# A three-hop graph convolution on one core: second-hop terms loaded later, one left-side addition moved behind right sides, and unit 0 projected pass by pass

## The chip, the cores and the metric

The kernel runs on one core of one Trainium2 chip. The time is device microseconds of one execution. Three executions of the kernel before gave 972.18 us in the median (970.66 to 973.86).

## The reference

```
h = relu(layernorm(x))                       # x: 8 x 2048 x 128
y_k = adj^k @ h, k = 1..3                    # adj: 2048 x 2048, symmetric pattern
out = x + h @ W0 + sum_k y_k @ (W_k + W_(k+3))
```

Both adjacency matrices of the layer are the same one, so the seven weights collapse to four (one term without a hop, three with one, two and three hops). The hops are applied in nested form: the term of the third hop is multiplied by adj, the next term is added, and so on. Three multiplications with adj remain.

## The kernel before

**Projection.** x is cut into 32 units of 128 rows and 4 batches. For each unit u VectorE takes the statistics (`stats`), GpSimd subtracts the mean (`centre`, L685), TensorE transposes the four blocks (`turn`, L750), ScalarE applies relu and rounds to the high part (`relu_turned`, L817), VectorE makes the low part (`turned_lo`, L966), and TensorE multiplies with the four weights in three passes, high by low weight, high by high, low by high (`project`, L767 to L769, one accumulation bank for each batch). ScalarE and VectorE scale the results out of the banks (`keep_terms`, `place_terms`). SyncE stores two of the four terms, called Y, to DRAM (`y_spill`).

Ahead of unit 0 TensorE runs WARM = 40 transposes of the identity (L801). Then come `turn(0)`, a wait for the low part of the weights (`v_ready`), and a loop over all units that puts `turn(u + 1)` ahead of `project(u)`. On VectorE the order is `stats(0)`, the sum of weights, `stats(1)`, `v_lo`, `turned_lo(0)`, `inverse_std(0)`, `stats(2)`.

**Hops.** Each hop is a fast 4 x 4 block product with 26 products (PRODUCTS). A product has a left side, a signed sum of blocks of adj, and a right side, a signed sum of blocks of the terms. It runs as two steps of 24 matmuls each, so there are 52 steps per hop and 156 in all. A step t = 2n + h needs its left side split in a high and a low part: ScalarE copies it to PSUM (L854) and rounds it (L857), VectorE takes the difference (`left_lo`, L984). It needs four right sides k = 4n to 4n + 3 (POOL L717, ACT L894, DVE L999, `right_lo`). VectorE adds each result bank to its targets (`gather`, L1021).

In the first hop the left sums are made from single tiles of 512 KB and written to DRAM (`a_sums`, from ScalarE's queue, L862, `keep_sum`) for the later hops. Nearly all of these additions are on GpSimd (L691), at places in its queue given by the table GPSIMD_ADDS. Two are on VectorE (L974), at places given by VECTOR_ADDS: the key m = 5t + i puts them ahead of the i-th piece of VectorE's work in step t. The pieces are `gather(2t - 1)`, `left_lo(t + 1)`, `gather(2t)`, and the two `right_lo`. An entry (t, i) names the i-th addition of step t. So (25, 3) at 118 = 5 * 23 + 3 stands ahead of `right_lo(50)` and `right_lo(51)`.

**Loads.** One SyncE queue issues all loads in the order of t. `load_a(t)` loads the tiles that step t is made of, and waits first for what held each slot: for an addition, or for a split and, if that tile was stored, for the store to have landed (`wait_split`, L508 and L511). `load_y(hop, b)` loads one block of Y, 1 MB, for the next hop. Y_LOADS says ahead of which `load_a(t)` each stands. Step 50 and 51 are each made of four tiles: 11, 41, 12, 31. The tiles of step 50 are T80 to T83, those of step 51 T84 to T87, in the order of issue; T88 is for step 52, T89 for step 53. Slots: T81 waits for the store of the sum of step 46, T82 for that of step 47, T83 for the split of step 48, T84 to T86 for the additions (50,0), (50,1), (50,2).

Of the kernel before, what the change touches and what calls it, by code (L numbers as in the profile page):

```python
# [5 lines left out]
P = 128  # L6
# [3 lines left out]
HB = B // 2  # L10
W = HB * C
UNITS = 2 * NB
# [185 lines left out]
}  # L198

VECTOR_ADDS = {  # L200
    114: [(24, 3)], 118: [(25, 3)],
}

A_SLOT = [
# [8 lines left out]

R_BY_VECTOR = (5, 7)

Y_LOADS = {21: (0, 22), 38: (0, 11), 46: (1, 41), 47: (1, 31), 48: (1, 42), 50: (1, 32), 53: (1, 12), 54: (1, 21), 55: (1, 22), 58: (1, 11)}

LK = 4 * 2 * P
RAW = 5
XIN = 4  # L220
YOUT = 4
STATS = 8
WARM = 40
RING = 8

EARLY = {18 + 2 * k: k for k in range(QB)}
# [63 lines left out]
LOADED = [(SP * r + h, b) for r in range(NP) for h in range(SP) for b, _ in LEFTS[r][0]]  # L290
TILE = {load: k for k, load in enumerate(LOADED)}
A_SLOTS = A_SLOT + [t % (RAW - 1) for t in range(NP * SP, STEPS)]
# [81 lines left out]
def build(nc, x, adj, weight, out):  # L374
    ctx = ExitStack()
    with ctx:
# [42 lines left out]
        ht_hi = [r_ring[:, 4 + v, 0, :] for v in range(2)]  # L419
        ht_lo = [r_ring[:, 4 + v, 1, :] for v in range(2)]  # L420
        v_hi = r_ring[:, 6, 0, :]
        v_lo = r_ring[:, 6, 1, :]

        ps_turn = [pb(f"ps_turn{v}", [P, W]) for v in range(2)]
        ps_proj = pb("ps_proj", [P, 6, TERMS * C])
# [139 lines left out]
        def _(sp):  # L565
# [18 lines left out]
            def wait_tile_done(k):  # L584

                if k >= len(LOADED):
                    wait_split(sp, NP * SP + k - len(LOADED))
                    return
                t, b = LOADED[k]
                for event in dict(LEFTS[t // SP][0])[b]:  # L590
                    wait_left(sp, event, t % SP)
# [28 lines left out]
            def wait_tiles_gone(b):  # L620

                for half in range(2):
                    slot = RAW + 2 * (SPILLED + FREED).index(b) + half
                    wait_tile_done(max(k for k in range(len(LOADED)) if A_SLOTS[k] == slot))

            def load_y(hop, b):

# [115 lines left out]
        @block.tensor  # L743
        def _(pe):
            def turn(u):
                pe.wait_ge(centred, u + 1)
                if u >= 2:
                    pe.wait_ge(ht_ready, u - 1)
                for b in range(HB):
                    last = nc.tensor.transpose(ps_turn[u % 2][:, b * P:(b + 1) * P],  # L750
                                               x_in[u % XIN][:, b * C:(b + 1) * C], ident[:])
                last.then_inc(turned, 1)

            def project(u):
                pe.wait_ge(ht_ready, u + 1)
                for b in range(HB):
                    cols = slice(b * P, (b + 1) * P)
                    m = HB * u + b
                    if m >= 6:
                        older, ob = divmod(m - 6, HB)  # L760
                        if ob:
                            pe.wait_ge(kept, (HB - 1) * older + ob)
                        else:
                            pe.wait_ge(placed, older + 1)
                    bank = ps_proj[:, m % 6, :]
                    hi, lo = ht_hi[u % 2][:, cols], ht_lo[u % 2][:, cols]
                    nc.tensor.matmul(bank, hi, v_lo, start=True, stop=False)  # L767
                    nc.tensor.matmul(bank, hi, v_hi, start=False, stop=False)  # L768
                    nc.tensor.matmul(bank, lo, v_hi, start=False, stop=True).then_inc(projected, 1)  # L769

            def step(t):
                n, h = divmod(t, SP)
                r = n % NP
                pe.wait_ge(a_ready, t + 1)
                for i in range(2):
                    e = 2 * t + i
                    if e >= QB:
                        pe.wait_ge(gathered, e - QB + 1)
                    elif e < 2:
                        pe.wait_ge(kept, (HB - 1) * (UNITS - 1))  # L780
                    else:
                        pe.wait_ge(kept, (HB - 1) * UNITS)
                        pe.wait_ge(placed, UNITS)
                    bank = ps_hop[e % QB]
                    for j in range(QB):
                        if h == 0 and i == 0:
                            pe.wait_ge(r_ready, QB * n + j + 1)
                        slot = (QB * n + j) % RING
                        u_hi, u_lo = r_ring[:, slot, 0, :], r_ring[:, slot, 1, :]
                        cols = slice((2 * j + i) * P, (2 * j + i + 1) * P)  # L790
                        hi, lo = a_hi[:, t % 2, cols], a_lo[:, t % 2, cols]

                        more = r > 0 and carried(r - 1)
                        nc.tensor.matmul(bank, hi, u_lo, start=j == 0 and not more, stop=False, skip_group_check=more)  # L794
                        nc.tensor.matmul(bank, hi, u_hi, start=False, stop=False, skip_group_check=more)  # L795
                        last = nc.tensor.matmul(bank, lo, u_hi, start=False, stop=j == QB - 1, skip_group_check=more)  # L796
                    last.then_inc(hop_done, 1)

            pe.wait_ge(ident_ready, 1)
            for _ in range(WARM):  # L800
                nc.tensor.transpose(ps_proj[:, 5, 0:P], ident[:], ident[:])  # L801
            turn(0)
            pe.wait_ge(v_ready, 1)
            for u in range(UNITS):
                if u + 1 < UNITS:
                    turn(u + 1)
                project(u)
            for t in range(STEPS):
                step(t)
# [124 lines left out]
        def _(dve):  # L934
            def stats(u):
                dve.wait_ge(x_landed[u % XIN], 16 * (u // XIN + 1))
                if u:
                    dve.wait_ge(stats_ready, u)
                for b in range(HB):
                    nc.vector.bn_stats(bn[:, b, :], x_in[u % XIN][:, b * C:(b + 1) * C]).then_inc(bn_ready, 1)  # L940
                dve.wait_ge(bn_ready, HB * (u + 1))
                for b in range(HB):
                    last = nc.vector.bn_aggr(mean_var[:, u % STATS, b, :], bn[:, b, :])  # L943
                last.then_inc(stats_ready, 1)
# [19 lines left out]
            def turned_lo(u):  # L964
                dve.wait_ge(ht_hi_ready, u + 1)
                nc.vector.scalar_tensor_tensor(out=ht_lo[u % 2], in0=ps_turn[u % 2][:], scalar=0.0,  # L966
                                               in1=ht_hi[u % 2].bitcast(F32), op0=ALU.max,
                                               op1=ALU.subtract).then_inc(ht_ready, 1)
# [33 lines left out]
            def gather(e):  # L1002
# [16 lines left out]
                for b in into:  # L1019
# [7 lines left out]
            nc.vector.tensor_tensor(w_raw[:, C:4 * C], w_raw[:, C:4 * C], w_raw[:, 4 * C:7 * C], ALU.add  # L1027
                                    ).then_inc(w_summed, 1)
            stats(1)
            dve.wait_ge(v_hi_ready, 1)  # L1030
            nc.vector.tensor_tensor(v_lo, w_raw[:, 0:4 * C], v_hi.bitcast(F32), ALU.subtract).then_inc(v_ready, 1)
            turned_lo(0)
            inverse_std(0)
            stats(2)
            for u in range(UNITS):
# [53 lines left out]
```

## Time and profile before

| | us |
|---|---|
| executions | 972.18 (970.66 to 973.86) |
| the profiled execution, whole | 973.39 |
| its span | 971.6 |
| PE busy | 961.0 |
| DVE busy | 780.7 |
| ACT busy | 630.3 |
| POOL busy | 613.1 |
| chain that ended last, share on PE | 93% |

The span goes from the first to the last instruction that the profiler saw; the rest of the time of the execution lies around it. A busy PE is one with a matmul in flight. "Idle before" is the time in which an engine had nothing in flight ahead of an instruction, with the instruction that released it.

### The profile page before, as it was taken

To read this page: it belongs to the slowest core of one execution; us is meant where nothing else is said; L and a number is where in the kernel's file an instruction comes from. 1 tells how busy PE (TensorE), PEld (TensorE's weight loads), DVE (VectorE), ACT (ScalarE), POOL (GpSimd) and SP (SyncE) were. 2 spreads that over 40 slices of the span, in tenths; PEclk is the share of its full clock that TensorE was granted. 3 is DMA by queue.
4 is the path that set the end of the run, shared out by engine and by line. 5 is a ranking of instruction groups with operands and counts; after the bars stand their busy time and mean duration, and the time that the engine had idled before them with its cause. 6 is when DMAs were issued, how large, how long until landed. Compare 5 with 4: busy or idle time off the path is not lost.

```text
span 971.6 us, 13494 instructions
## 1 busy us (share of the span) xinstructions
PE 961.0 (99%) x4296; PEld 795.0 (82%) x4296; DVE 780.7 (80%) x1316; ACT 630.3 (65%) x1070; POOL 613.1 (63%) x415
## 2 busy tenths in 40 slices
PE   9999999999999999899999999999999999999998
PEld 7888888888788888788888888888888888888887
DVE  6889698868878887698678879888897778779875
ACT  6899887776777776555555556565656555555652
POOL 3335599989999987743466276767874573294340
PEclk9999999999999999999999999999999999999999
DMA  5999978847644787832234225556642324224433
GB/s 178 293 255 283 277 285 292 300 176 271 227 174 152 281 291 251 326 107 100 96 141 141 91 105 206 195 185 231 214 151 99 105 91 145 94 91 170 154 129 130
DMA packets 57879, 181.70 MB, mean 187 GB/s; under 512 B 5968, under 2 KB 5968, under 8 KB 55248
## 3 DMA queue, kind: packets, MB, share of 16 engines
q1 hardware_dynamic: 48592, 155.67, 47.6%
q10 hardware_dynamic: 9216, 25.17, 6.6%
q8 instruction: 34, 0.56, 0.2%
q14 instruction: 37, 0.30, 0.1%
HBM read 136.77 MB, written 44.04 MB: 186 GB/s over the span
## 4 chain that ended last, share of the span: by engine, by line
PE 93%; DMA 2%; POOL 2%; issue 1%; DVE 0%; ACT 0%; SPq 0%; POOLq 0%; DVEq 0%; ACTq 0%
PE ps_proj L794 27%; PE ps_proj L795 27%; PE ps_proj L796 27%; PE ps_proj L767 3%; PE ps_proj L769 3%; PE ps_proj L768 3%; DMA a_raw<-panels 2%; POOL a_raw L691 2%; PE ps_turn L750 1%; PE ps_proj L801 1%; DMA a_sums<-a_raw 1%; POOL u_blocks L691 1%; DVE a_lo L984 0%; POOL r_sum L717 0%; ACT a_hi L857 0%
## 5 line engine op out<-in xcount | busy, mean ns | idle before, releaser
L794 PE MATMUL ps_proj<-r_ring,a_hi 128*128 128x512 f32 x1248 | 486.6, 390 | 5.0 <-DVE a_lo L984 3.2
L795 PE MATMUL ps_proj<-r_ring,a_hi 128*128 128x512 f32 x1248 | 486.1, 389 | 0.0
L796 PE MATMUL ps_proj<-r_ring,a_lo 128*128 128x512 f32 x1248 | 486.0, 389 | 0.0
L1021 DVE TENSOR_TENSOR u_blocks<-u_blocks,ps_proj 128x512 f32<-128x512 f32 x468 | 307.2, 684 | 120.8 <-PE ps_proj L796 120.3
L857 ACT ACTIVATE a_hi<-a_raw 128x1024 fp32r<-128x1024 f32 x139 | 147.5, 1061 | 269.3 <-PE ps_proj L796 268.6
L717 POOL TENSOR_TENSOR r_sum<-u_blocks 128x512 f32<-128x512 f32 x172 | 235.7, 1389 | 107.7 <-ACT r_ring L894 107.1
L794 PEld LDWEIGHTS ps_proj<-r_ring,a_hi 128*128 128x128 f32 x1248 | 234.7, 188 | 55.1 <-DVE a_lo L984 3.6
L796 PEld LDWEIGHTS ps_proj<-r_ring,a_lo 128*128 128x128 f32 x1248 | 234.7, 188 | 48.7
L795 PEld LDWEIGHTS ps_proj<-r_ring,a_hi 128*128 128x128 f32 x1248 | 234.7, 188 | 48.5
L999 DVE TENSOR_TENSOR r_ring<-ps_turn,r_ring 128x512 fp32r<-128x512 f32 x308 | 197.7, 681 | 1.8 <-ACT r_ring L894 1.7
L984 DVE TENSOR_TENSOR a_lo<-a_raw,a_hi 128x1024 fp32r<-128x1024 f32 x105 | 139.1, 1325 | 21.9 <-ACT a_hi L857 21.9
L894 ACT ACTIVATE r_ring<-r_sum 128x512 fp32r<-128x512 f32 x244 | 150.3, 616 | 0.0
L891 ACT ACTIVATE ps_turn<-r_sum 128x512 f32<-128x512 f32 x240 | 139.6, 582 | 5.4 <-POOL r_sum L717 5.0
L717 POOL TENSOR_TENSOR r_sum<-r_sum,u_blocks 128x512 f32<-128x512 f32 x72 | 99.0, 1387 | 46.3 <-ACT r_ring L894 43.5
L717 POOL TENSOR_TENSOR r_sum<-u_blocks,r_sum 128x512 f32<-128x512 f32 x36 | 46.3, 1312 | 64.1 <-ACT r_ring L894 64.1
L691 POOL TENSOR_TENSOR a_raw<-a_raw 128x1024 f32<-128x1024 f32 x33 | 79.5, 2411 | 11.3 <-DMA a_raw<-panels 10.0
L984 DVE TENSOR_TENSOR a_lo<-ps_proj,a_hi 128x1024 fp32r<-128x1024 f32 x51 | 62.3, 1222 | 22.0 <-ACT a_hi L857 21.9
L725 POOL TENSOR_TENSOR u_blocks<-u_blocks,a_raw 128x512 f32<-128x512 f32 x32 | 45.2, 1417 | 28.6 <-DMA a_raw<-x_units 28.5
L685 POOL TENSOR_TENSOR r_sum<-r_sum,mean_var 128x512 f32<-128x512 f32 x24 | 27.7, 1155 | 46.4 <-DVE mean_var L943 44.3
L767 PE MATMUL ps_proj<-r_ring 128*128 128x512 f32 x128 | 52.9, 414 | 0.7 <-DVE r_ring L966 0.7
L835 ACT ACTIVATE a_raw<-ps_proj,rstd 128x256 f32<-128x256 f32 x96 | 46.7, 486 | 9.8 <-PE ps_proj L769 9.6
L769 PE MATMUL ps_proj<-r_ring 128*128 128x512 f32 x128 | 50.3, 393 | 0.0
(48 smaller groups left out, 587.6 us busy)
## 6 DMA issues: line engine op xcount, KB each, us to landing
a_raw<-panels SPq DMA_DIRECT2D x98, 512.0 KB, 3.5
a_raw<-a_sums SPq DMA_DIRECT2D x64, 512.0 KB, 3.3
y_spill<-a_raw SPq DMA_DIRECT2D x32, 512.0 KB, 4.4
u_blocks<-y_spill SPq DMA_DIRECT2D x16, 1024.0 KB, 7.0
u_blocks<-panels SPq DMA_DIRECT2D x30, 512.0 KB, 5.5
a_sums<-a_raw ACTq DMA_DIRECT2D x22, 512.0 KB, 5.0
a_raw<-x_units SPq DMA_DIRECT2D x32, 256.0 KB, 3.7
out<-u_blocks ACTq DMA_DIRECT2D x32, 256.0 KB, 2.3
```

The lines of the kernel that those rows point to most:

```text
L691: nc.gpsimd.tensor_tensor(into, one, two, op).then_inc(a_added, 1)
L717: nc.gpsimd.tensor_tensor(into, first, second, ALU.add if sign > 0 else ALU.subtract).then_inc(r_added, 1)
L767: nc.tensor.matmul(bank, hi, v_lo, start=True, stop=False)
L794: nc.tensor.matmul(bank, hi, u_lo, start=j == 0 and not more, stop=False, skip_group_check=more)
L795: nc.tensor.matmul(bank, hi, u_hi, start=False, stop=False, skip_group_check=more)
L796: last = nc.tensor.matmul(bank, lo, u_hi, start=False, stop=j == QB - 1, skip_group_check=more)
L857: nc.scalar.activation(a_hi[:, t % 2, :], raw, ACT.Copy).then_inc(a_hi_ready, 1)
L891: nc.scalar.activation(ps_right[k % 2][:], right_side(k), ACT.Copy)
L894: nc.scalar.activation(r_ring[:, k % RING, 0, :], right_side(k), ACT.Copy).then_inc(r_hi_ready, 1)
L984: nc.vector.tensor_tensor(a_lo[:, t % 2, :], raw, a_hi[:, t % 2, :].bitcast(F32), ALU.subtract).then_inc(a_ready, 1)
L999: nc.vector.tensor_tensor(r_ring[:, k % RING, 1, :], raw, r_ring[:, k % RING, 0, :].bitcast(F32), ALU.subtract).then_inc(r_ready, 1)
L1021: last = nc.vector.tensor_tensor(to, to, ps_hop[e % QB], ALU.add if into[b] > 0 else ALU.subtract)
```

## The change

```
 VECTOR_ADDS = {
-    114: [(24, 3)], 118: [(25, 3)],
+    114: [(24, 3)], 120: [(25, 3)],
 }
-Y_LOADS = {21: (0, 22), 38: (0, 11), 46: (1, 41), 47: (1, 31), 48: (1, 42), 50: (1, 32), 53: (1, 12), 54: (1, 21), 55: (1, 22), 58: (1, 11)}
+Y_LOADS = {21: (0, 22), 38: (0, 11), 46: (1, 41), 47: (1, 31), 53: (1, 42), 54: (1, 32), 55: (1, 12), 56: (1, 21), 57: (1, 22), 58: (1, 11)}
-WARM = 40
+WARM = 20

@@ wait_tiles_gone: the same tile is waited for, an empty list is allowed
-                    wait_tile_done(max(k for k in range(len(LOADED)) if A_SLOTS[k] == slot))
+                    tiles = [k for k in range(len(LOADED)) if A_SLOTS[k] == slot]
+                    if tiles:
+                        wait_tile_done(tiles[-1])

+            def project_first():
+
+                for i, (left, right) in enumerate(((ht_hi, v_hi), (ht_lo, v_hi), (ht_hi, v_lo))):
+                    if i == 0:
+                        pe.wait_ge(v_hi_ready, 1)
+                        pe.wait_ge(ht_hi_ready, 1)
+                    elif i == 1:
+                        pe.wait_ge(ht_ready, 1)
+                    else:
+                        turn(1)
+                        pe.wait_ge(v_ready, 1)
+                    for b in range(HB):
+                        last = nc.tensor.matmul(ps_proj[:, b, :], left[0][:, b * P:(b + 1) * P], right,
+                                                start=i == 0, stop=i == 2)
+                        if i == 2:
+                            last.then_inc(projected, 1)
+
             turn(0)
-            pe.wait_ge(v_ready, 1)
-            for u in range(UNITS):
+            project_first()
+            for u in range(1, UNITS):

             stats(1)
+            turned_lo(0)
             dve.wait_ge(v_hi_ready, 1)
             nc.vector.tensor_tensor(v_lo, ...).then_inc(v_ready, 1)
-            turned_lo(0)
             inverse_std(0)
```

The Y blocks 42 and 32 of the second hop are issued ahead of the tiles of steps 53 and 54 in place of 48 and 50; 12, 21 and 22 each go up to two places later. The addition (25, 3) stands ahead of `gather(47)` in step 24, behind `right_lo(50)` and `right_lo(51)` of step 23. Unit 0 is projected pass by pass: first the high part by the high weight for all four batches, then the low part, then `turn(1)` and the low weight. VectorE makes the low part of unit 0 ahead of the low weight.

## Rows read from the trace of the kernel before

**Rows 1.** Waits of TensorE: engine, line, releaser, us in total, times, longest.

```profile
PE ps_proj L794 <- DVE a_lo L984: 3.2, 1, 3.2
PE ps_proj L794 <- DVE r_ring L999: 1.9, 1, 1.9
PE ps_proj L801 <- POOL ident L676: 1.5, 1, 1.5
```

**Rows 2.** Timeline 4.9 to 13.3 us: start, us, instruction, idle before.

```profile
4.94 1.26 POOL L685 TENSOR_TENSOR x_more<-x_more,mean_var 128x512 f32<-128x512 f32 x1 [3.47 <-DVE mean_var L943]
...
8.16 0.60 PE L750 MATMUL ps_turn<-ident,x_more 128*128 128x128 f32 x4
8.80 0.60 ACT L817 ACTIVATE r_ring<-ps_turn 128x512 fp32r<-128x512 f32 x1 [2.84 <-PE ps_turn L750]
9.43 0.69 DVE L966 SCALAR_TENSOR_TENSOR r_ring<-ps_turn,r_ring 128x512 fp32r<-128x512 f32 x1 [1.67 <-ACT r_ring L817]
10.14 0.82 DVE L940 BATCH_NORM_STATS2 bn<-r_sum 128x6 f32<-128x128 f32 x4
10.17 0.50 PE L767 MATMUL ps_proj<-r_ring 128*128 128x512 f32 x1 [0.73 <-DVE r_ring L966]
...
11.46 1.04 POOL L685 TENSOR_TENSOR r_sum<-r_sum,mean_var 128x512 f32<-128x512 f32 x1 [2.79 <-DVE mean_var L943]
...
13.07 0.60 PE L750 MATMUL ps_turn<-ident,r_sum 128*128 128x128 f32 x4
```

**Rows 3.** Identity transposes (L801): length, PE busy (count), PEld busy, PEclk, DMA, GB/s.

```profile
1.50:6.10 4.60, 4.58 (x22) 4.58 (x23) 1.00 0.87 299
6.10:8.05 1.95, 1.95 (x19) 1.95 (x18) 1.00 0.18 67
```

**Rows 4.** Timeline 236 to 249 us, VectorE, GpSimd and TensorE around (25, 3).

```profile
236.80 1.22 DVE L974 TENSOR_TENSOR u_blocks<-u_blocks 128x1024 f32<-128x1024 f32 x1
...
243.34 2.29 DVE L974 TENSOR_TENSOR a_raw<-a_raw 128x1024 f32<-128x1024 f32 x1 [0.83 <-POOL a_raw L691]
...
243.26 1.28 POOL L717 TENSOR_TENSOR r_sum<-u_blocks 128x512 f32<-128x512 f32 x1
...
246.29 0.50 PE L794 MATMUL ps_proj<-r_ring,a_hi 128*128 128x512 f32 x1 [1.88 <-DVE r_ring L999]
```

**Rows 5.** Timeline of GpSimd, 367 to 392 us, and TensorE after it.

```profile
367.29 1.29 POOL L717 TENSOR_TENSOR r_sum<-u_blocks 128x512 f32<-128x512 f32 x1
372.44 2.41 POOL L691 TENSOR_TENSOR a_raw<-a_raw 128x1024 f32<-128x1024 f32 x1 [3.86 <-DMA a_raw<-panels]
...
377.31 4.90 POOL L691 TENSOR_TENSOR a_raw<-a_raw 128x1024 f32<-128x1024 f32 x2
...
387.05 4.87 POOL L691 TENSOR_TENSOR a_raw<-a_raw 128x1024 f32<-128x1024 f32 x2 [1.23 <-DMA a_raw<-panels]
...
395.27 0.80 PE L794 MATMUL ps_proj<-r_ring,a_hi 128*128 128x512 f32 x1 [3.15 <-DVE a_lo L984]
```

**Rows 6.** SyncE's queue, 357 to 376 us: two Y blocks; T83 and T84.

```profile
357.00 0.94 SPq L636 DMA_DIRECT2D u_blocks<-y_spill  x2
...
372.79 2.41 SPq L618 DMA_DIRECT2D a_raw<-panels  x2
```

**Rows 7.** DMAs issued at 354.08, 359.52, 358.04 and 382.24 us: KB, us to landing.

```profile
a_sums<-a_raw ACTq DMA_DIRECT2D x1, 512.0 KB, 3.3
...
a_sums<-a_raw ACTq DMA_DIRECT2D x1, 512.0 KB, 9.2
...
a_raw<-panels SPq DMA_DIRECT2D x1, 512.0 KB, 12.9
...
a_raw<-panels SPq DMA_DIRECT2D x1, 512.0 KB, 4.7
```

**Rows 8.** Windows without a wait, and behind step 51's: PE, PEld, DVE, ACT, POOL, PEclk, DMA, GB/s.

```profile
260.00:360.00 100.00, 100.00 (x443) 82.80 (x442) 82.62 (x117) 74.56 (x110) 93.81 (x58) 1.00 0.59 216
...
395.24:398.65 3.41, 3.38 (x8) 2.71 (x9) 3.17 (x5) 2.70 (x5) 3.41 (x4) 0.50 1.02 422
```

## The prediction

> **What bounds the kernel now.** I read the table of busy time first: TensorE is busy for 961.0 of 971.6 us, so only its gaps and its slow stretches can be won. The waits of TensorE list them [rows 1]: 3.2 us for a left side, 1.9 us for a right side, 1.5 us at the start; a fourth, of 0.7 us, stands in the timeline ahead of the first projection [rows 2]. The timelines say where they are and what made them late. At the start the transposes of the identity hold TensorE while unit 0 is already centred (4.94 + 1.26 = 6.20 us), so that the turn of unit 0 comes out at 8.16 us, the first projection at 10.17 and the turn of unit 2 at 13.07 [rows 2]. The 1.9 us gap ends at 246.29, in step 24 [rows 4]; the 3.2 us gap at 395.27, ahead of step 51 [rows 5]. Behind the second one the granted clock is 0.50, that is 1.2 GHz, for 3.41 us, after TensorE had stood for 3.15 us; behind the shorter gap no such stretch follows [rows 4, 8].
>
> **Y loads moved: 4.6 us.** The chain into step 51, from its end: GpSimd finishes (51,1) and (51,2) at 387.05 + 4.87 = 391.92, and TensorE starts at 395.27, 3.35 us later (two ScalarE copies and one VectorE subtraction) [rows 5]. (51,1) waited for tile T86, issued at 382.24 when (50,2) ended, 4.7 us under way [rows 7]. The pair (50,1), (50,2) could start only at 377.31, because (50,0) stood until 372.44 behind a tile, 3.86 us idle [rows 5]. That tile, T81, waits for the store of the sum of step 46, which took 9.2 us where the store one step earlier took 3.3 [rows 7]. Between them lie the two Y blocks, 2 MB, issued at 357.00 [rows 6].
>
> Without these 2 MB the store issued at 359.52 should land after about 3.3 us, at 362.8, and T81 one load later, 366.1 to 367.5 (a tile with nothing beside it I put at the 3.3 us of that store, one with company at 4.7) [rows 7]. GpSimd is free from its right side at 367.29 + 1.29 = 368.58 [rows 5], so (50,0) runs 3.86 us earlier. The next limit is T83: it waits for the split of step 48 and is issued at 372.79 as before [rows 6], so it lands at 376.1 to 377.5. (50,2) then ends 2.4 us later, 378.5 to 379.9, where it ended at 377.31 + 4.90 = 382.21. A right side and (51,0) follow, 1.3 and 2.4 us, to 382.2 at the earliest; T86 lands 3.3 to 4.7 us after (50,2), 384.6 at the latest. (51,1) and (51,2) take 4.87, and TensorE could start at 387.1 to 389.5 plus 3.35, that is 390.4 to 392.8. It is due at 395.27 - 3.15 = 392.12. So of the 3.15 us between 0 and 0.7 stay; I take 0.2. The slow clock goes with the gap, since the 1.9 us gap had none: 8 matmuls took 3.38 us, 0.42 each, where 443 took 100 us, 0.227 each [rows 8], so about half of 3.38, 1.69 us, comes back. Together 3.15 - 0.2 + 1.69 = 4.6. Bounds: 2.5 with 0.7 left and the clock's loss counted at a third, 4.8 with nothing left.
>
> What the moved loads cost: they now stand among the tiles of steps 53 and 54, in a stretch where four more Y blocks go out. T89 waits for the store of step 51 as before, with one Y block beside it as before, and T90 stands behind one Y block. SyncE issues each DMA some 3.5 us earlier than before relative to its clock time, as (51,2) ends earlier. Steps 53 and later need one 512 KB tile per 5.44 us (24 matmuls of 0.227 us), and at the 422 GB/s of [rows 8] a step can carry 2.3 MB, four times that. Y 42 is first needed at step 54, 32 at step 58. I cost this at nothing; if the cover fails, it is by the length of a late tile (rival C).
>
> **(25, 3) behind the right sides: 1.4 us.** Before, the addition holds VectorE to 243.34 + 2.29 = 245.63, the two right_lo come after it, and TensorE stops for 1.88 us in step 24, six matmuls in. Now the right sides go out at once and step 24 doesn't stop. It started six matmuls (6 x 0.227) ahead of 244.25, at 242.9, so step 25 is due at 242.9 + 5.44 = 248.3. It needs the left side with (25, 3). VectorE reaches the addition after two right_lo, at some 243.8. The same work took 1.22 us where GpSimd was idle, and 2.29 us where GpSimd's 243.26 + 1.28 = 244.54 lay over it [rows 4]. If it runs only from 244.54, it ends near 245.65, as before. From the end of an addition to TensorE's start it is 3.35 us [rows 5], so step 25 can start at 249.0 and TensorE waits 0.7 us. Before, step 25 started at 246.29 + 18 x 0.227 = 250.4. The gain is 250.4 - 249.0 = 1.4. If the addition takes 2.29 us from 243.8, it is 1.0; the most is 1.9, with no wait left.
>
> The page SBUF — State Buffer of the Trainium skill, section Who interferes with whom, says that a VectorE instruction with two SBUF inputs and a GpSimd one that reads SBUF hold the shared pair of ports for a whole instruction each, the other blocked. By that rule the addition starts at 244.54 whether VectorE comes at 243.34 or 243.8, and the gain is 1.4; by a plain slowdown it is 1.0. The trace's 2.29 = 1.20 of waiting + 1.09 agrees.
>
> **The start: 1.6 us.** 22 identity transposes lie in 1.50 to 6.10 and 19 in 6.10 to 8.05 [rows 3]: 0.21 us each, then 0.10, so the pace doubles near 6.1 us, within a run of transposes, though the clock column says 1.00 in both. Twenty take 20 x 0.21 = 4.2 us and end at 5.7. turn(0) then starts at 6.25 in place of 8.16 [rows 2]. If TensorE is at its quick pace by then, the chain is: turn 0.60, ScalarE from 6.90 to 7.50, first pass at 7.55 (0.9 us for four matmuls), low part at 7.55 + 0.69 = 8.24 and low weight 0.66 later, second pass to 9.4, turn(1) to 9.85, third pass to 10.8 (durations from [rows 2]). But turn(2) needs unit 2 centred. VectorE's statistics of it started at 10.14 and GpSimd ended at 12.50 [rows 2], 2.36 us later; they now start after the low weight, 8.9, and the reciprocal, at 9.1, so turn(2) comes at 11.45. It was at 13.07. The gain is 1.6, and 0.7 of TensorE's time becomes a wait for unit 2. The later units follow TensorE, as TensorE waits for nothing in them [rows 1]. Bounds: -1.0 to 2.3. The lower end is TensorE at 1.2 GHz from 7.6 on: 12 matmuls of 3.38 / 8 = 0.42 us [rows 8] and a turn of 0.84 end at 13.5, against 13.07, and 0.5 more if it lasts on.
>
> The page TensorE: Matmul & The Clock Gate of the Trainium skill, section Part 4: PE-mode transpose, says that transposes don't engage the full clock. By that rule the start would be rival A whatever the number of transposes; the doubling inside them in [rows 3] speaks against it.
>
> **Sum.** 4.6 + 1.4 + 1.6 = 7.6 us, against the profiled execution's 973.39 (span 971.6 and 1.8 around it): 965.8. The median of before lies 1.2 us below that execution, perhaps as not every execution has the slow clock behind the gap. I take a quarter of it off: 965.5. The tail behind the last matmul is not touched.
>
> **Rivals.**
> A, the clock is not up when unit 0 is projected: fewer transposes, then a gap of 0.5 us and one of 0.7. For it: those 20 all lie in the slow part of [rows 3]. Against: that part ended soon after the 20th. With 3.4 us at half pace from 7.6, as in [rows 8], 1.7 us are lost; unit 0 ends at 10.8 + 1.7 = 12.5, a gain of 0.5, or of -1.0 at the worst. Time 966.6 to 968.1, say 967.3.
> B, the Y loads were not what held step 51: the store stays slow for its own reasons, or GpSimd, with six left additions (14.6 us) and its right sides in 25 us, holds it. For it: GpSimd is busy for 93.81 of 100 us ahead of there [rows 8]. Against: 3.86 and 1.23 us of idle, both ended by a DMA [rows 5]. Half of the 3.15 us stays, the clock's loss goes: 967.1; if all stays, 970.4.
> C, slower: the six Y blocks in a row hold back a tile of step 53 to 55. A tile behind two Y blocks took 12.9 us [rows 7]. T91 is issued near 395.7 and needed by some 410.5, so it decides from 14.8 us on; each us beyond is one lost, with the clock's 1.7 once the gap reaches some 3 us. To end slower than before it needs a tile some 6 to 8 us late; time 973 to 977, say 975.5.
>
> **How the numbers follow.** Forecast 0.57, A 0.24, B 0.13, C 0.04; 0.02 for what I don't see. The likeliest's own range is 963.9 to 967.3. The range to the other cases is 963.4 to 969.0. A change under 0.3%, 2.9 us, can't be told from none here. Faster holds the forecast, A and most of B: 0.89; same the rest of B and some of C: 0.07; slower 0.04.
>
> **What would show it.** Right: no wait of TensorE over 0.5 us ahead of step 51, no stretch at 0.50 there, the store of step 46 under 5 us, (50,0) directly behind a right side; the 1.9 us wait gone and one of about 0.7 at step 25 for a left side; turn(0) near 6.3 us, first projection near 7.6, a wait for GpSimd ahead of turn(2). Wrong: projections of unit 0 spaced 0.42 us (A), a wait left ahead of step 51 with GpSimd busy without a break (B), a new wait for a left side in steps 53 to 56 (C).

## The result and the profile after

| | before | after |
|---|---|---|
| median of the first comparison, us | 972.31 (6 runs) | 967.67 (6 runs) |
| range | 970.66 to 973.86 | 964.82 to 968.59 |
| ratio | | 0.9946, interval 0.9929 to 0.9962 |
| profiled execution, us | 973.39 | 967.75 |
| its span | 971.6 | 965.9 |

The change is 0.54% faster by the ratio, 4.6 us by the medians; the forecast was 6.7 us, 965.5 against a median of 972.18 then. A second comparison gave 966.18 for the changed kernel (ratio 0.9954, 0.9941 to 0.9967). Both lie in the range of 963.4 to 969.0, above the point. Sorted by part, two of the three terms were too large in the profile, and the largest one was taken from a single execution of a kernel whose executions differ.

The waits of TensorE in the kernel after (engine, line, releaser, us, times, longest), the answer to [rows 1]:

```profile
PE ps_proj L820 <- POOL ident L678: 1.5, 1, 1.5
PE ps_proj L813 <- DVE a_lo L1003: 1.2, 1, 1.2
PE ps_turn L752 <- POOL x_more L687: 0.9, 1, 0.9
PE ps_proj L785 <- ACT r_ring L836: 0.8, 1, 0.8
```

The 3.2 us and the 1.9 us are gone. The 1.2 us is the wait at step 25 that the forecast put at 0.7. No wait ahead of step 51 is left.

The start of the kernel after, timeline (start, us, instruction, idle before), the answer to [rows 2]:

```profile
1.52 3.72 PE L820 MATMUL ps_proj<-ident 128*128 128x128 f32 x20 [1.52 <-POOL ident L678]
...
6.18 0.66 PE L752 MATMUL ps_turn<-ident,x_more 128*128 128x128 f32 x4 [0.94 <-POOL x_more L687]
...
7.62 3.65 PE L785 MATMUL ps_proj<-r_ring 128*128 128x512 f32 x8 [0.78 <-ACT r_ring L836]
...
11.11 0.60 PE L752 MATMUL ps_turn<-ident,r_sum 128*128 128x128 f32 x4
...
15.12 1.04 POOL L687 TENSOR_TENSOR r_sum<-r_sum,mean_var 128x512 f32<-128x512 f32 x1 [3.61 <-DVE mean_var L962]
...
16.22 0.66 PE L752 MATMUL ps_turn<-ident,r_sum 128*128 128x128 f32 x4
```

The same stretch in windows (length; PE, PEld, DVE, ACT, POOL busy with counts; PEclk; DMA; GB/s):

```profile
4.30:7.60 3.30, 1.60 (x13) 1.14 (x12) 2.24 (x15) 1.34 (x3) 1.33 (x2) 1.00 0.58 212
7.70:11.05 3.35, 3.35 (x8) 2.53 (x9) 2.65 (x11) 0.09 (x1) 1.46 (x2) 0.50 0.23 78
11.10:14.00 2.90, 2.85 (x17) 2.25 (x16) 1.63 (x5) 2.26 (x6) 0.41 (x1) 1.00 0.36 90
```

turn(0) comes at 6.18 in place of 8.16 and the first pass at 7.62, as worked out. But the granted clock is 0.50, the level of 1.2 GHz, just while the first two passes run, after two gaps of 0.94 and 0.78 us: 8 matmuls take 3.35 us. turn(3) is at 16.22; before it was at 16.28. Against the profiled execution of the kernel before, the start gained nothing here.

Step 51 in the kernel after, timeline of GpSimd, the answer to [rows 5]:

```profile
367.51 1.33 POOL L719 TENSOR_TENSOR r_sum<-u_blocks 128x512 f32<-128x512 f32 x1
368.77 2.43 POOL L693 TENSOR_TENSOR a_raw<-a_raw 128x1024 f32<-128x1024 f32 x1
371.13 2.60 POOL L719 TENSOR_TENSOR r_sum<-u_blocks 128x512 f32<-128x512 f32 x2
373.65 4.93 POOL L693 TENSOR_TENSOR a_raw<-a_raw 128x1024 f32<-128x1024 f32 x2
378.54 1.29 POOL L719 TENSOR_TENSOR r_sum<-u_blocks 128x512 f32<-128x512 f32 x1
379.80 2.41 POOL L693 TENSOR_TENSOR a_raw<-a_raw 128x1024 f32<-128x1024 f32 x1
382.37 2.41 POOL L693 TENSOR_TENSOR a_raw<-a_raw 128x1024 f32<-128x1024 f32 x1 [0.16 <-DMA a_raw<-panels]
385.30 2.41 POOL L693 TENSOR_TENSOR a_raw<-a_raw 128x1024 f32<-128x1024 f32 x1 [0.52 <-DMA a_raw<-panels]
```

(50,0) follows its right side at 368.77 without the 3.86 us of idle time, (50,2) ends at 378.58 (forecast 378.5 to 379.9), (51,2) at 387.71 (forecast 387.1 to 389.5). (50,1) and (50,2) run without a pause behind two right sides, so it was GpSimd's own work and not T83 that set the end of (50,2). The store of step 46's sum takes 5.2 us here, 5.0 in a second profile of this kernel; 3.3 was forecast and 9.2 measured before:

```profile
a_sums<-a_raw ACTq DMA_DIRECT2D x1, 512.0 KB, 5.2
```

### The profile page after: what moved, and what is told of

The parts are those of the page before. It is cut to its first block, busy times and chain, and to the rows that moved or that the text cites. A ratio compares the mean times of both kernels' runs of the same rounds, so it can differ in the third digit from the quotient of the medians.

```text
span 965.9 us, 13454 instructions
## 1 busy us (share of the span) xinstructions
PE 958.0 (99%) x4276; PEld 791.5 (82%) x4276; DVE 782.7 (81%) x1316; ACT 630.4 (65%) x1070; POOL 612.5 (63%) x415
## 4 chain that ended last, share of the span: by engine, by line
PE 74%; POOL 7%; issue 4%; DMA 2%; DVE 0%; ACT 0%; POOLq 0%; SPq 0%; ACTq 0%; DVEq 0%
PE ps_proj L813 25%; PE ps_proj L815 25%; PE ps_proj L814 25%; POOL a_raw L693 3%; POOL r_sum L719 3%; DMA a_raw<-panels 2%; POOL u_blocks L693 1%; DMA u_blocks<-panels 1%; DVE a_raw L993 0%; DVE a_lo L1003 0%; ACT a_hi L876 0%; POOLq L540 0%; SPq L618 0%; POOLq L539 0%; DVE u_blocks L1040 0%
## 5 line engine op out<-in xcount | busy, mean ns | idle before, releaser
L1003 DVE TENSOR_TENSOR a_lo<-a_raw,a_hi 128x1024 fp32r<-128x1024 f32 x105 | 141.3, 1345 | 21.7 <-ACT a_hi L876 21.6
L769 PE MATMUL ps_proj<-r_ring 128*128 128x512 f32 x124 | 51.2, 413 | 0.0
L771 PE MATMUL ps_proj<-r_ring 128*128 128x512 f32 x124 | 48.8, 393 | 0.0
```

What stands on the lines that cost most here:

```text
L1003: nc.vector.tensor_tensor(a_lo[:, t % 2, :], raw, a_hi[:, t % 2, :].bitcast(F32), ALU.subtract).then_inc(a_ready, 1)
```

## The experiments

All ratios are against the kernel before, run beside them; each is taken over paired runs and can differ a little from the quotient of the two medians. The executions of the kernel before differ by their mean granted clock, and so do those of its variants; a mean of 0.998 over 970 us is one stretch of 3.4 us at half clock (a low stretch, below). The kernel before was run in three later groups, 67 executions in all: 27 had a mean of 1.000 and 40 a lower one. In the first group the medians were 969.93 (1.000, 11 executions) and 972.93 (0.998, 22), in the second 970.03 and 972.61. That is 2.6 to 3.0 us, more than the 1.7 us that such a stretch takes itself. A longer wait ahead of the stretch would make up the rest; the timed executions don't show their waits.

**The Y loads alone**, on the kernel before:

```diff
-... 48: (1, 42), 50: (1, 32), 53: (1, 12), 54: (1, 21), 55: (1, 22), 58: (1, 11)}
+... 53: (1, 42), 54: (1, 32), 55: (1, 12), 56: (1, 21), 57: (1, 22), 58: (1, 11)}
```

> The kernel before with the Y loads moved alone. Theory: the two Y blocks ahead of step 50's tiles delayed the store of the sum of step 46 and with it the tiles of steps 50 and 51. Without them the store takes 3 to 5 us, the wait ahead of step 51 goes (3.2 us), and the stretch at 0.50 behind it. The waits of 1.9 us in step 24 and 0.7 us at the start stay. 4.8 us less than the profiled execution of before; in the median 3.5 to 4.8, as some executions of before may lack the slow stretch. Rival: the moved loads and the earlier right sides only work together, and a wait of 1 us or more stays ahead of step 51; then 2 us or less.

Measured: 968.81 against 972.07, ratio 0.9971 (0.9956 to 0.9985), 3.3 us. No wait ahead of step 51 is left; the store of step 46's sum takes 3.3 us, against 9.2 in [rows 7]:

```profile
a_sums<-a_raw ACTq DMA_DIRECT2D x1, 512.0 KB, 3.3
```

Ten of 12 executions have a mean clock of 1.000, against 11 of 35 before. Those ten have a median of 968.67, only 1.3 us under the ones of before at 1.000. So the part works by the mechanism of the forecast, and its worth is an average over some 4 us in executions with the low clock and 1.3 us in those without.

**A second profile of the kernel before.**

> The kernel before, a second profile. Of 35 executions of it 11 had a mean clock of 1.000 (968.9 to 971.7 us), 22 had 0.998, 2 had 0.996. Theory: the wait ahead of step 51 is there in each, of varying length, 2 to 3.5 us, and where it is short or lies well, no slow stretch follows. Rival: it is there only in some executions, and then the moved Y loads gain nothing in the others.

970.33 us, clock 1.000. TensorE's turn(3), at 16.28 in the first profile, and its waits, in its timeline:

```profile
16.76 0.60 PE L750 MATMUL ps_turn<-ident,r_sum 128*128 128x128 f32 x4
...
246.32 0.50 PE L794 MATMUL ps_proj<-r_ring,a_hi 128*128 128x512 f32 x1 [1.36 <-DVE r_ring L999]
...
393.49 0.50 PE L794 MATMUL ps_proj<-r_ring,a_hi 128*128 128x512 f32 x1 [1.32 <-DVE a_lo L984]
```

The wait ahead of step 51 is 1.32 us here, where [rows 5] show 3.15, and no low stretch follows. The same store took 7.9 us in place of 9.2. My 2 to 3.5 us for the wait was too narrow; it is there in both profiles, and it is shorter where the store was.

**One of the two Y blocks moved.**

```diff
-... 48: (1, 42), 50: (1, 32), 53: (1, 12), 54: (1, 21), 55: (1, 22), ...
+... 50: (1, 32), 53: (1, 42), 54: (1, 12), 55: (1, 21), 57: (1, 22), ...
```

> The kernel before with one of the two Y blocks moved: 42 goes behind the tiles of step 51, 32 stays ahead of those of step 50. Theory: 1 MB ahead of the store of step 46's sum in place of 2 MB: the store takes 5 to 7 us where it took 9.2 with both and 3.3 with none, and its tile comes some 2 us earlier; GpSimd still has to wait for it by 1 to 2 us and the wait ahead of step 51 is 0.5 to 2 us; the median lies 1.5 to 3 us below before. Rival: only the block next to the tiles counts, as DMAs of one queue run in order; then the store stays at 8 us or more and nothing is gained.

Measured: 969.46 against 970.98; the ratio of the paired runs is 0.9992 (0.9979 to 1.0006), no difference that can be told. The store, then its consequence in the timelines of GpSimd and TensorE:

```profile
a_sums<-a_raw ACTq DMA_DIRECT2D x1, 512.0 KB, 7.7
```

```profile
370.74 2.43 POOL L691 TENSOR_TENSOR a_raw<-a_raw 128x1024 f32<-128x1024 f32 x1 [2.19 <-DMA a_raw<-panels]
...
392.98 0.50 PE L794 MATMUL ps_proj<-r_ring,a_hi 128*128 128x512 f32 x1 [0.80 <-DVE a_lo L984]
```

I had 5 to 7 us for the store. With 1 MB ahead it took 7.7 us, about what it took with 2 MB in the second profile (7.9). The rival named 8 us or more and no gain, and is nearer. What the store shares the DMAs with counts, but not in proportion to its bytes; why is open.

**(25, 3) alone.**

```diff
-    114: [(24, 3)], 118: [(25, 3)],
+    114: [(24, 3)], 120: [(25, 3)],
```

> The kernel before with the addition (25,3) behind the right sides alone. Theory: the 1.9 us wait in step 24 becomes a wait for the left side at step 25, 0.7 to 1.2 us long, so that step 25 starts 0.7 to 1.4 us earlier. The 3.2 us wait ahead of step 51 and the slow clock behind it stay, as the chain into step 51 follows TensorE. 0.7 to 1.4 us less in all. Rival: the chain into step 51 doesn't follow TensorE (it runs on DMAs and GpSimd); then its wait grows by what step 25 gained, and the time is that of before within 0.3 us.

Measured: 971.15 against 972.07, ratio 0.9993 (0.9978 to 1.0008): not told apart from nothing. The profile does show the mechanism (timeline of TensorE):

```profile
249.33 0.50 PE L794 MATMUL ps_proj<-r_ring,a_hi 128*128 128x512 f32 x1 [0.40 <-DVE a_lo L984]
...
394.08 0.50 PE L794 MATMUL ps_proj<-r_ring,a_hi 128*128 128x512 f32 x1 [3.00 <-DVE a_lo L984]
```

Step 25 starts at 249.33 with 0.40 us of waiting. In [rows 4] step 24 went on at 246.29, so step 25 started at 250.4. The wait ahead of step 51 stays. Whether it grows by what was gained this one profile can't say, as that wait alone ranges from 1.3 to 3.15 in the kernel before. Four profiles together can. With both Y blocks ahead of step 50's tiles TensorE was due at step 51 (its start less the wait) at 392.12 [rows 5], at 392.17 in the second profile above, at 391.08 here and at 392.49 in the next experiment; it went on at 395.27, 393.49, 394.08 and 395.24. The end of the wait does not follow TensorE, so up to the length of the wait, what TensorE gains ahead of it is lost in it. That is the rival. The medians at clock 1.000 fit it: 969.75 us (6 executions) against 969.93 (11).

**The start alone.** The start of the changed kernel, with the tables of before.

> The kernel before with the start alone (20 turns ahead, unit 0 pass by pass, low part of unit 0 ahead of the low weight). In the changed kernel's profile TensorE was at 0.50 from 7.7 to 11.1 us and unit 3 was turned at 16.22, against 16.28 before: nothing gained. Theory: the start gains nothing in an execution with the slow stretch (0 to 0.3 us), and 1.5 to 2 us in one without it; the executions differ by that much, and their median is 0 to 1 us below before. Rival: what is gained by unit 3 is lost later whatever the clock; then all executions are within 0.3 us of before, but for its own slow stretch.

Measured: 973.03 against 972.07, ratio 1.0013 (0.9997 to 1.0030). Alone it is no gain, more likely a loss. Only two of 12 executions are at 1.000; eight are at 0.996 or 0.995, that is two or three low stretches, where the kernel before has two of 35 at 0.996 and none below. The profiled one has the start at full clock, turn(3) at 14.97 us, 1.3 us earlier than before, and two low stretches later. Timeline of TensorE, then the windows of the first one:

```profile
245.09 0.50 PE L813 MATMUL ps_proj<-r_ring,a_hi 128*128 128x512 f32 x1 [1.91 <-DVE r_ring L1018]
...
395.24 0.50 PE L813 MATMUL ps_proj<-r_ring,a_hi 128*128 128x512 f32 x1 [2.75 <-DVE a_lo L1003]
```

```profile
243.20:245.10 1.90, 0.01 (x1) 0.02 (x1) 1.90 (x3) 0.64 (x1) 1.90 (x2) 1.00 0.85 300
245.70:249.10 3.40, 3.40 (x10) 2.68 (x9) 3.40 (x6) 3.40 (x6) 3.40 (x2) 0.51 0.55 211
```

Here a gap of 1.91 us is followed by 3.4 us at half clock; in [rows 4, 8] one of 1.88 us was not. So the same gap costs 1.9 or 3.6 us, by execution. The theory was right that the clock makes the executions differ, by 7 us here, but put it at the start alone. Its 1.5 to 2 us without a low stretch did not come: the two executions at 1.000 took 968.9 and 969.9 us, against a median of 969.93 for the 11 before, 0.5 us or so. For these the rival, that the gain is lost later, is not out; the waits into step 51 under (25, 3) alone say where.

**The changed kernel again.**

> The changed kernel itself, more executions and a second profile. In its first profile the clock was at 0.50 from 7.7 to 11.1 us and nowhere else; of six executions three had a mean clock of 1.000, at 964.8 to 968.0. Theory: the time falls in groups by the mean clock: executions at 1.000 are 2 to 3 us below those at 0.998, as one slow stretch costs 1.7 us and what it holds up. Rival: the spread comes from late DMAs and the clock only follows; then a profile at 1.000 can be as slow as one at 0.998.

Measured: 966.18, ratio 0.9954 (0.9941 to 0.9967), mean clock 1.000 in five of six executions and 0.999 in one. This time the profiled execution had the clock up from the first pass on, and turn(3) came at 14.87 us. At step 25 it waited 1.39 us:

```profile
1.53 4.53 PE L820 MATMUL ps_proj<-ident 128*128 128x128 f32 x20 [1.53 <-POOL ident L678]
5.92 1.12 PE L752 MATMUL ps_turn<-ident,x_more 128*128 128x128 f32 x4
7.82 2.09 PE L785 MATMUL ps_proj<-r_ring 128*128 128x512 f32 x8 [0.78 <-ACT r_ring L836]
...
11.60 0.66 PE L752 MATMUL ps_turn<-ident,r_sum 128*128 128x128 f32 x4 [0.33 <-POOL r_sum L687]
14.87 0.66 PE L752 MATMUL ps_turn<-ident,r_sum 128*128 128x128 f32 x4
...
248.54 0.50 PE L813 MATMUL ps_proj<-r_ring,a_hi 128*128 128x512 f32 x1 [1.39 <-DVE a_lo L1003]
```

The 20 turns and turn(0) took 4.53 and 1.12 us here, the slow pace, where they took 3.72 and 0.66 in the first profile; there the clock was up before turn(0) and fell at the first pass, here it came up only behind turn(0) and stayed. Five profiles in all have this start with 20 turns: the two of the changed kernel, the start alone and the two with other slots below. Only the first has the low stretch; in the other four turn(3) is at 14.71 to 15.05.

Of the two sets of six, the eight at 1.000 took 964.8 to 968.0 us, 966.1 in the median, the two at 0.999 967.6 and the two at 0.998 967.8 and 968.6. The medians differ by the 2 us of the theory, but with two executions on one side, and the groups overlap: the two profiled executions, at 1.000 and 0.998, took 967.27 and 967.75 us. The rival holds for part of the spread.

**More turns, and no rest in the start.** 28 turns ahead, and five more behind turn(0):

```diff
-WARM = 20
+WARM = 28
             turn(0)
+            for _ in range(5):
+                nc.tensor.transpose(ps_proj[:, 5, 0:P], ident[:], ident[:])
             project_first()
```

> The changed kernel with 28 turns ahead in place of 20 and 5 more turns of the identity between turn(0) and the first pass, so that TensorE never rests before it. Theory: the clock stays up in unit 0, matmuls there are spaced 0.23 us, turn(1) comes near 9.5 us in place of 11.11 and turn(3) near 14.6 in place of 16.22; 1.6 us less than the changed kernel's profiled execution, 966.1, with granted clock 1.000, and a narrower spread. Rival: turns don't keep the clock up, or it falls for another reason; then spacing 0.43 us in unit 0 and the time is the changed kernel's plus up to 0.8 us for the turns. Second rival: the 1.6 us come back as a longer wait at step 25, as the DMAs that feed it don't follow TensorE; then unit 3 is early and step 25 is not.

Measured: 967.29, ratio 0.9958 (0.9938 to 0.9979). Nine of 12 executions at 1.000 with a median of 965.73, fastest 964.98, 0.4 us below the eight of the changed kernel at 1.000; three at 0.998 or 0.996, above 970.9. In the profiled one, the slowest, the start ran at full clock, with turn(3) at 15.04, which four of the five profiles without the extra turns also show. Step 25 started at 247.66 with 0.30 us of waiting, so the second rival is out. But the wait ahead of step 51 was back (timeline of TensorE, then of GpSimd):

```profile
392.18 0.79 PE L814 MATMUL ps_proj<-r_ring,a_hi 128*128 128x512 f32 x1 [2.79 <-DVE a_lo L1006]
```

```profile
378.92 2.42 POOL L694 TENSOR_TENSOR a_raw<-a_raw 128x1024 f32<-128x1024 f32 x1 [0.90 <-DMA a_raw<-panels]
383.96 4.87 POOL L694 TENSOR_TENSOR a_raw<-a_raw 128x1024 f32<-128x1024 f32 x2 [2.62 <-DMA a_raw<-panels]
```

(51,1) waited 2.62 us for T86. It took 7.0 us from its issue, against 3.6 in the first profile of the changed kernel. So the move of the Y loads leaves a chain with little to spare, 0.3 us in the first profile of the changed kernel (VectorE's part of step 51's left side ends at 391.01, its first matmul starts at 391.31) and nothing in the second (it ends at 390.35, and TensorE stands from 390.27 to 390.40). One late tile brings the wait back, with 6.8 us at half clock here. This costs more than what the start can win. What made T86 late is open; T87 is issued half a us behind it where it takes 3.6 us as well.

**40 turns, with the new order.**

```diff
-WARM = 20
+WARM = 40
```

> The changed kernel with 40 turns ahead in place of 20. Theory: turn(0) comes at 8.0 to 8.9 us as before the change, the clock is up and stays up through unit 0; first pass 1.4 us behind turn(0); turn(1) near 11.3 us, turn(3) at 16.3 to 17; the time is that of the changed kernel within 1 us, with all or nearly all executions at 1.000 but for those with a wait ahead of step 51. Rival: the slow stretch comes from the pauses ahead of the first pass, not from the fewer turns; then it appears here too and the time is 1 to 2 us above the changed kernel.

Measured: 968.16, ratio 0.9973 (0.9960 to 0.9986), 2 us above the changed kernel run beside it; seven of eight executions at 1.000. No low stretch lies in the start, as the theory has it, though the pause ahead of the first pass is there (0.78 us); but the time is more than 1 us above, which it excluded. turn(3) is at 15.83, against 14.87, so the longer warm-up costs 1.0 us. T86 is late again, 6.9 us under way, and TensorE waits 2.37 us ahead of step 51 and nothing at step 25, where it waited 1.23 and 1.39 us in the changed kernel:

```profile
a_raw<-panels SPq DMA_DIRECT2D x1, 512.0 KB, 6.9
```

```profile
392.14 0.50 PE L813 MATMUL ps_proj<-r_ring,a_hi 128*128 128x512 f32 x1 [2.37 <-DVE a_lo L1003]
```

**Tiles of step 51 in free slots.** The Y blocks that moved leave slots 9 to 12 empty until step 53:

```diff
 A_SLOT: entry 84 (T84) 1 -> 11, entry 85 (T85) 2 -> 10, entry 86 (T86) 3 -> 12
```

> The changed kernel with the tiles T84, T85, T86 of step 51 in slots 11, 10, 12, which the moved Y blocks leave free, in place of 1, 2, 3. They then need no addition of step 50 to be done. Theory: what is left of the chain into step 51 runs from one addition over a tile's load to the next; in profiles with a load of T86 of 7 us in place of 3.5 TensorE waited 2.4 to 2.8 us there. With the loads ahead, (51,1) follows (51,0) without a wait for a tile, (51,2) ends near 387 us, no wait ahead of step 51 in any execution, and the executions above 968 us go. The median moves by 0.5 us or less against the changed kernel's 966.2. Rival: GpSimd's own work holds the chain, and the end of (51,2) does not move; then long executions stay.

Measured: 965.89 against 972.34, ratio 0.9938 (0.9916 to 0.9960), all six executions within 965.2 to 967.0. GpSimd's timeline has no wait for a tile in it, and the last addition ends at 384.93, where it ended at 387.71 and 387.04 in the two profiles of the changed kernel:

```profile
376.29 1.30 POOL L719 TENSOR_TENSOR r_sum<-u_blocks 128x512 f32<-128x512 f32 x1
377.55 4.91 POOL L693 TENSOR_TENSOR u_blocks<-u_blocks 128x1024 f32<-128x1024 f32 x2
382.53 2.40 POOL L693 TENSOR_TENSOR u_blocks<-u_blocks,a_raw 128x1024 f32<-128x1024 f32 x1
```

Step 25 starts at 247.99 here, against 249.74 and 248.54, so 1.75 and 0.55 us of the difference were there before, and 1.0 to 1.6 us are the slots. This shows that what was left of waiting in the chain was addition, slot, load. That no execution above 968 us is left can't be told from six, as the changed kernel has one in 12. This version has the lowest ratio of all, but the intervals overlap with the changed kernel's.

**Two tiles of step 25 in free slots as well.**

```diff
 A_SLOT: as above, and entry 46 (21 of step 25) 3 -> 11, entry 47 (32) 4 -> 12
```

> As the one with step 51's tiles in free slots, and two tiles of step 25 (21 and 32) in slots 11 and 12 in place of 3 and 4. Theory: (25,1) waited for a tile that was issued only when (24,2) was done; issued with its neighbour it lands 1.5 to 2.4 us earlier, GpSimd's idle time of 2.5 us ahead of (25,1) goes, and the wait of 1.2 to 1.4 us at step 25 becomes 0 to 0.3. The time is 1 to 1.4 us below that of the other. Rival: the tiles, issued close together, share the DMAs and land as late as before, or the time won comes back as a wait ahead of step 51; then no difference.

Measured: 967.37, ratio 0.9952 (0.9935 to 0.9969). GpSimd's 2.5 us of idle time ahead of (25,1) go, yet nothing is won. The seven executions all lie at or above 967.03, the six of the one before at or below it, 1.5 us in the median. TensorE waits in two places in place of one (its timeline, then VectorE and GpSimd).

```profile
242.25 0.50 PE L813 MATMUL ps_proj<-r_ring,a_hi 128*128 128x512 f32 x1 [0.42 <-DVE a_lo L1003]
...
249.37 0.50 PE L813 MATMUL ps_proj<-r_ring,a_hi 128*128 128x512 f32 x1 [0.92 <-DVE a_lo L1003]
```

```profile
235.41 2.40 POOL L693 TENSOR_TENSOR a_raw<-a_raw,u_blocks 128x1024 f32<-128x1024 f32 x1
235.58 3.31 DVE L993 TENSOR_TENSOR u_blocks<-u_blocks 128x1024 f32<-128x1024 f32 x1
238.03 3.13 POOL L693 TENSOR_TENSOR a_raw<-a_raw,u_blocks 128x1024 f32<-128x1024 f32 x1 [0.22 <-DMA u_blocks<-panels]
...
241.12 3.80 POOL L719 TENSOR_TENSOR r_sum<-u_blocks 128x512 f32<-128x512 f32 x3
...
244.50 1.51 DVE L993 TENSOR_TENSOR a_raw<-a_raw 128x1024 f32<-128x1024 f32 x1
```

The idle time of GpSimd was the place where VectorE's addition (24, 3) ran alone, in 1.22 us [rows 4]. Now (25,1) stands there, until 235.41 + 2.40 = 237.81, and VectorE's addition ends 1.08 us behind it, at 238.89. GpSimd's (25,2), begun at 238.03, ends 2.27 us behind that, 3.13 us in all in place of 2.41. The two engines took turns. (25, 3) shows it again: it began at 244.50 and ended at 246.01, 1.09 us behind GpSimd's right sides. So the left side of step 24, which needs (24, 3), is late, and TensorE waits for it at 242.25. Another place for (24, 3) was not tried.

**turn(1) a pass earlier**, with 28 and 5 turns.

```diff
                     elif i == 1:
+                        turn(1)
                         pe.wait_ge(ht_ready, 1)
                     else:
-                        turn(1)
                         pe.wait_ge(v_ready, 1)
```

> The changed kernel with 28 turns ahead, 5 more behind turn(0), and turn(1) ahead of the second pass of unit 0 in place of the third. Theory: turn(3) comes 5.1 us behind turn(1), over ScalarE, VectorE's low part, its share of unit 0's results, the statistics of unit 3 and GpSimd; turn(1) at 8.8 to 9.2 us gives turn(3) at 14 to 14.5, where TensorE is the limit again; 0.3 to 0.7 us less than the changed kernel in executions at clock 1.000, and no slow stretch at the start. Rival: unit 1's low part and unit 0's results don't hang on turn(1) but on the low weight; then turn(3) stays at 14.9 and the time is the changed kernel's.

Measured: 965.95, ratio 0.9942 (0.9919 to 0.9965). turn(1) at 9.19, but turn(2) at 11.81 and turn(3) at 15.07, as in the changed kernel at full clock (14.87): the rival. TensorE waited 0.18 us for unit 2 to be centred ahead of turn(2) all the same.

**All together**, 28 and 5 turns, the early turn(1), and the slots of steps 25 and 51.

> All of it together: the slots of steps 25 and 51, 28 turns, 5 more, turn(1) ahead of the second pass. Theory: no wait of TensorE over 0.5 us but those of the start, mean clock 1.000 in nearly every execution, 964.0 to 965.5 us in the median, 1 to 2 us under the changed kernel. Rival: as each gain shifts TensorE against the loads, a new wait for a left side comes up elsewhere, and the time is within 0.5 us of the changed kernel.

Measured: 966.89, ratio 0.9946 (0.9925 to 0.9967), the time of the changed kernel. In its profile one wait of 0.55 us is left, at step 25, and the clock is at 1.000; but it is no faster, near the rival's number. No version tried is shown to be faster than the changed kernel. Its timeline around (25, 3):

```profile
242.06 1.29 POOL L720 TENSOR_TENSOR r_sum<-u_blocks 128x512 f32<-128x512 f32 x1
242.38 2.05 DVE L996 TENSOR_TENSOR a_raw<-a_raw 128x1024 f32<-128x1024 f32 x1
```

## Why the prediction came out as it did

**The start, 1.6 us forecast.** Against the profiled execution of before it gave 0.0 in the profile of the result. The step that failed is that TensorE would be "at its quick pace by then": the clock was up ahead of turn(0) and fell to 0.50 as the first pass began. That is rival A, with a gain of 0.5 stated, and turn(2) at 12.48 against 13.07 agrees; the term missing from it is turn(3), which waited to 16.22 for unit 3, whose statistics stand behind unit 1's low part and unit 0's results on VectorE. In a second profile, at full clock, turn(3) came 1.4 us earlier than 16.28, and turn(2) at 11.60 (forecast 11.45). So the chain was right for its case, though TensorE came to its quick pace later than the forecast has it. Nor was 16.28 usual: in the four other profiles with the old start turn(3) is at 16.71 to 16.83, as the turns came to the quick pace later. Against these the new start brings turn(3) 1.7 to 2.1 us earlier at full clock and 0.5 to 0.6 with the low stretch. The chance of 0.24 for A fits: one of the five profiles with 20 turns shows the stretch, and two of the 12 timed executions of the changed kernel have a mean of 0.998, the profiled one among them.

**(25, 3), 1.4 us forecast.** Step 25 started at 249.74, against 250.4, so 0.65 us in the profile. The forecast took the additions on GpSimd ahead of (25, 3) to be where they were. They ended at 244.01, not 243.26, as the tile that they began with was 6.0 us under way, against 5.3, and landed 0.7 us later. The mechanism held, the input was one execution's. In the profile of the result VectorE's addition began 0.07 us behind the start of a right side of GpSimd and took 2.30 us, as before, so the case in which waiting for GpSimd and a plain slowdown differ did not arise there. It arose in two variants. With all changes together it began 0.32 us behind the start of a right side and took 2.05 us; with step 25's tiles in free slots it began 0.42 us ahead of the end of the right sides and took 1.51 us, and (24, 3) took 3.31. It ended 1.08 to 1.09 us behind the end of the GpSimd instruction that it met in all of these and in [rows 4]; a slowdown by a factor would not give this. The page SBUF — State Buffer of the Trainium skill (Who interferes with whom) has a VectorE instruction with two SBUF inputs contend with a GpSimd one that reads SBUF, by a lock; these rows agree.

**Y loads, 4.6 us forecast.** In the profiles it is 5.0: span 5.7 us shorter, less the 0.65 of step 25. The wait and the slow stretch went, 3.15 and 1.7. The store took 5.2 us there, not the 3.3 of the forecast, without harm, as GpSimd was busy until 368.77 anyway. The step that failed is the size against the median: the forecast took the wait of 3.15 us and the low clock from one execution and put only 0.3 us aside for executions that lack them. 27 of 67 lack the stretch, and in a second profile the wait was 1.32. Alone, the part gives 3.3 us by the medians and 2.8 by the ratio (interval 1.5 to 4.3). That the low clock follows only a gap near 3 us was also taken from one execution: one of 1.91 us was followed by it, one of 3.00 not. With 3.3 in place of 4.6, and 0.65 in place of 1.4, the sum is 5.5 with the start at full clock and 4.0 without, against 4.6 and 4.8 measured.

**What the start does to the rest.** Adding the parts by their ratios gives -2.8, -0.7 and +1.3 us, 2.2 us in all, against 4.5 to 5.2 for the three together. The forecast added them. Two things make the parts worth less alone. The start alone brings more low stretches behind the two waits, and with the waits gone these have no gap to follow. And while the wait ahead of step 51 stands, its end does not follow TensorE, so what step 25 and the start gain is lost in it. This second one does not hang on the clock: at 1.000 the parts give 1.3, 0.2 and 0.5 us by the medians, 2.0 in all, and the changed kernel 3.9 (966.12, five executions, against 970.03, 12). How much each of the two makes was not measured, by runs of two parts together, and the intervals of the three (each some 1.5 us wide on either side) would cover most of the difference.

**Rivals B and C.** B is out: the store fell from 9.2 to 5.2 us in the changed kernel, to 3.3 with the Y loads moved alone, and GpSimd kept up. But its thought that something other than the Y loads can hold that chain was right for two of the variants' profiles (28 and 5 turns, 40 turns): a single late tile. C did not show: no wait for a left side in steps 53 to 56 in any profile.

## What to carry to other kernels

Where the profiled execution shows a long wait, look at a second one, and at the mean clock of each timed execution, before the wait is priced: here the profiled wait was 3.15 us and another execution of the same kernel had 1.32. A large load that nobody needs soon, issued ahead of small ones on the critical chain, is worth moving behind them, and the buffers that it frees can hold those small ones. An earlier start is worth something only if the waits behind it that do not move with it are gone. Idle time of one engine can be the place where another one works undisturbed: look at what runs there before it is filled.

## What the runs showed of the hardware

TensorE's granted clock fell to 0.50 after gaps of 0.94 and 0.78 us with a turn between them, and after single gaps of 1.91, 2.75, 2.79 and 3.15 us; after gaps of 1.36, 1.88, 2.37 and 3.00 us in other executions it stayed at 1.00. The length of a gap alone does not decide it.

Transposes of the identity alone brought TensorE to its quick pace: with nothing else on it their spacing went from 0.21 to 0.10 us near 6.1 us [rows 3]. This doesn't go with Part 4: PE-mode transpose on the page TensorE: Matmul & The Clock Gate of the Trainium skill, by which transposes don't engage the full clock. That more of them keep the clock up is not shown: in the three profiles with 28 turns and five more no low stretch lies in the start, but neither does one in four of the five with 20 turns.

A VectorE addition with both inputs in SBUF took 1.22 us alone and ended 1.08 to 1.09 us behind the end of the GpSimd instruction that it met, four times, so that it took 1.51 to 3.31 us.

A store of 512 KB took 3.3 to 5.5 us with no Y block ahead of it, in nine profiles, 7.7 with 1 MB ahead and 7.9 to 9.2 with 2 MB, in four.
